# First six projection tiles taken chunk by chunk from eleven loads, with new orders on three engines

## What was changed

The first loads are cut from six into eleven: the first left weights as 128 output columns (64 KB) and the remaining 256, x's first chunk as two halves of 256 tokens, and every later chunk of weights and of x by itself, in order of use. TensorE takes the first six tiles chunk by chunk, so that all six fill during the third chunk; before, they filled one after another over the last two chunks together. The warm-up has 15 matmuls for 17. The orders of TensorE, ScalarE and VectorE are changed throughout, one pair of calls of GpSimd too; sizes and the number of later matmuls stay. The diff, cut to what the prediction speaks of:

```diff
-WARM_UP = 17
+WARM_UP = 15
...
-FIRST_WEIGHTS = [(0, LEFT), (0, RIGHT), (1, LEFT), (2, LEFT), (1, RIGHT), (2, RIGHT)]
+FIRST_WEIGHTS = [(0, LEFT, 0, P), (0, LEFT, P, H), (0, RIGHT, 0, H), (1, LEFT, 0, H), (1, RIGHT, 0, H),
+                 (2, LEFT, 0, H), (2, RIGHT, 0, H)]
+
+
+def weights_ready(chunk, side, oc=HC - 1):
+
+    return max(i for i, (c, k, first, _) in enumerate(FIRST_WEIGHTS)
+               if c == chunk and k == side and first <= oc * P) + 1
+
+
+def first_x_part(i):
+
+    return (0, slice(i * TOK // 2, (i + 1) * TOK // 2)) if i < 2 else (i - 1, slice(0, TOK))
 
...
 TILES = [
-    ("m", 0, 0), ("m", 0, 1), ("m", 0, 2), ("m", 0, 3), ("m", 0, 4), ("m", 0, 5), ("lin", 0), ("lin", 1),
-    ("lin", 2), ("lin", 3), ("m", 1, 0), ("m", 1, 1), ("lin", 4), ("m", 1, 2), ("m", 1, 3), ("m", 1, 4),
-    ("m", 1, 5), ("lin", 5), ("ht", 0, 0), ("ht", 0, 1), ("ht", 0, 2), ("lin", 6), ("lin", 7), ("m", 2, 0),
-    ("m", 2, 1), ("m", 2, 2), ("m", 2, 3), ("m", 2, 4), ("lin", 8), ("m", 2, 5), ("lin", 9), ("ht", 1, 0),
-    ("ht", 1, 1), ("ht", 1, 2), ("lin", 10), ("lin", 11), ("m", 3, 0), ("m", 3, 1), ("m", 3, 2),
-    ("m", 3, 3), ("m", 3, 4), ("m", 3, 5), ("lin", 12), ("lin", 13), ("lin", 14), ("lin", 15),
+    ("m", 0, 0), ("m", 0, 1), ("m", 0, 2), ("m", 0, 3), ("m", 0, 4), ("m", 0, 5), ("lin", 0),
+    ("lin", 2), ("lin", 1), ("lin", 3), ("m", 1, 0), ("m", 1, 1), ("lin", 4), ("m", 1, 2), ("m", 1, 3),
+    ("m", 1, 4), ("m", 1, 5), ("lin", 5), ("ht", 0, 0), ("ht", 0, 1), ("ht", 0, 2), ("lin", 7),
+    ("lin", 6), ("m", 2, 0), ("m", 2, 1), ("m", 2, 2), ("m", 2, 3), ("m", 2, 4), ("m", 2, 5),
+    ("lin", 9), ("lin", 8), ("ht", 1, 0), ("lin", 10), ("ht", 1, 1), ("ht", 1, 2), ("lin", 11),
+    ("m", 3, 0), ("m", 3, 1), ("m", 3, 2), ("m", 3, 3), ("m", 3, 4), ("m", 3, 5), ("lin", 12),
+    ("lin", 13), ("lin", 14), ("lin", 15),
...
-            sp.dma_start(raw_w[0][LEFT][:, 0], w_feat[0, LEFT, :, 0]).then_inc(w0_landed[LEFT][0], DMA)
-            sp.dma_start(x_in[0][:, 0], x_feat[0, :, 0]).then_inc(x0_landed[0], DMA)
-            sp.dma_start(raw_w[0][RIGHT][:, 0], w_feat[0, RIGHT, :, 0]).then_inc(w0_landed[RIGHT][0], DMA)
-            sp.dma_start(x_in[0][:, 1:HC], x_feat[0, :, 1:HC]).then_inc(x0_landed[1], DMA)
-            for k in (LEFT, RIGHT):
-                sp.dma_start(raw_w[0][k][:, 1:HC], w_feat[0, k, :, 1:HC]).then_inc(w0_landed[k][1], DMA)
+            def first_weights(i):
+                c, k, first, last = FIRST_WEIGHTS[i]
+                sp.dma_start(raw_w[0][k][:, c, first:last], w_feat[0, k, :, c, first:last])\
+                  .then_inc(w0_landed[i], DMA)
+
+            def first_x(i):
+                c, columns = first_x_part(i)
+                sp.dma_start(x_in[0][:, c, columns], x_feat[0, :, c, columns]).then_inc(x0_landed[i], DMA)
+
+            first_weights(0)
+            first_x(0)
+            first_x(1)
+            first_weights(1)
+            first_weights(2)
+            first_x(2)
+            first_weights(3)
+            first_weights(4)
+            first_x(3)
+            first_weights(5)
+            first_weights(6)
...
             def project_first():
 
-
-                pe.wait_ge(w0_hi_done, FIRST_WEIGHTS.index((0, LEFT)) + 1)
-                for half in range(2):
-                    pe.wait_ge(x0_hi_done, half + 1)
-                    for oc in range(HC):
-                        first_part(LEFT, oc, 0, 0, half)
-                pe.wait_ge(w0_lo_done, FIRST_WEIGHTS.index((0, LEFT)) + 1)
-                for oc in range(HC):
-                    first_part(LEFT, oc, 0, 2)
-                pe.wait_ge(x0_lo_done, 1)
-                for oc in range(HC):
-                    first_part(LEFT, oc, 0, 1)
-                pe.wait_ge(w0_hi_done, FIRST_WEIGHTS.index((0, RIGHT)) + 1)
-                for part in (0, 1):
-                    for oc in range(HC):
-                        first_part(RIGHT, oc, 0, part)
-                pe.wait_ge(w0_lo_done, FIRST_WEIGHTS.index((0, RIGHT)) + 1)
-                for oc in range(HC):
-                    first_part(RIGHT, oc, 0, 2)
-
                 for side in (LEFT, RIGHT):
                     for oc in range(HC):
-                        for hc in range(1, HC):
-                            if oc == 0:
-                                pe.wait_ge(w0_hi_done, FIRST_WEIGHTS.index((hc, side)) + 1)
-                                pe.wait_ge(x0_hi_done, hc + 2)
-                            first_part(side, oc, hc, 0)
-                            if oc == 0:
-                                pe.wait_ge(x0_lo_done, hc + 1)
-                            first_part(side, oc, hc, 1)
-                        for hc in range(1, HC):
-                            if oc == 0:
-                                pe.wait_ge(w0_lo_done, FIRST_WEIGHTS.index((hc, side)) + 1)
-                            last = first_part(side, oc, hc, 2)
-                        last.then_inc(tile_full, 1)
+                        pe.wait_ge(w0_hi_done, weights_ready(0, side, oc))
+                        if side == LEFT and oc == 0:
+                            for half in range(2):
+                                pe.wait_ge(x0_hi_done, half + 1)
+                                first_part(LEFT, 0, 0, 0, half)
+                        else:
+                            first_part(side, oc, 0, 0)
+                        pe.wait_ge(w0_lo_done, weights_ready(0, side, oc))
+                        first_part(side, oc, 0, 2)
+                        if oc == 0:
+                            pe.wait_ge(x0_lo_done, 1)
+                        first_part(side, oc, 0, 1)
+                for side in (LEFT, RIGHT):
+                    pe.wait_ge(w0_hi_done, weights_ready(1, side))
+                    pe.wait_ge(x0_hi_done, 3)
+                    for oc in range(HC):
+                        first_part(side, oc, 1, 0)
+                    pe.wait_ge(x0_lo_done, 2)
+                    for oc in range(HC):
+                        first_part(side, oc, 1, 1)
+                    pe.wait_ge(w0_lo_done, weights_ready(1, side))
+                    for oc in range(HC):
+                        first_part(side, oc, 1, 2)
+                for side in (LEFT, RIGHT):
+                    pe.wait_ge(w0_hi_done, weights_ready(2, side))
+                    pe.wait_ge(x0_hi_done, 4)
+                    for oc in range(HC):
+                        first_part(side, oc, 2, 0)
+                        if oc == 0:
+                            pe.wait_ge(x0_lo_done, 3)
+                        first_part(side, oc, 2, 1)
+                        if oc == 0:
+                            pe.wait_ge(w0_lo_done, weights_ready(2, side))
+                        first_part(side, oc, 2, 2).then_inc(tile_full, 1)
...
             project_first()
             linear(0)
+            linear(2)
             linear(1)
-            linear(2)
             scores(0)
             scores(1)
+            linear(3)
             scores(2)
             scores(3)
-            linear(3)
+            project(1, 0)
             context(0)
-            context(1)
-            project(1, 0)
             project(1, 1)
             linear(4)
+            context(1)
             project(1, 2)
+            project(1, 3)
             context(2)
             context(3)
-            project(1, 3)
             project(1, 4)
             project(1, 5)
...
             def first_weights_high(i):
-                c, kind = FIRST_WEIGHTS[i]
-                act.wait_ge(w0_landed[kind][min(c, 1)], DMA)
-                nc.scalar.activation(w_hi[:, 0, kind, c], raw_w[0][kind][:, c], ACT.Copy)\
+                c, kind, first, last = FIRST_WEIGHTS[i]
+                act.wait_ge(w0_landed[i], DMA)
+                nc.scalar.activation(w_hi[:, 0, kind, c, first:last], raw_w[0][kind][:, c, first:last], ACT.Copy)\
                   .then_inc(w0_hi_done, 1)
...
             first_weights_high(1)
             first_weights_high(2)
             first_weights_high(3)
+            first_weights_high(4)
+            first_weights_high(5)
+            first_weights_high(6)
             m_high(0, 0)
-            first_weights_high(4)
+            first_linear_high()
             m_high(0, 1)
-            first_weights_high(5)
-            first_linear_high()
-            second_x_high(0)
             m_high(0, 2)
             m_high(0, 3)
             m_high(0, 4)
+            second_x_high(0)
+            m_high(0, 5)
             hlin_high(0)
-            m_high(0, 5)
+            second_weights_high(LEFT)
             hlin_high(1)
             second_x_high(1)
+            exponent(0)
+            second_x_high(2)
             hlin_high(2)
-            second_x_high(2)
-            exponent(0)
             attention_high(0)
...
+            attention_high(8)
             hlin_high(14)
-            attention_high(8)
             root_table()
             hlin_high(15)
             squares(14)
             output(11)
             ln_root(7)
```

(301 more changed lines are left out.)

7 lines of the change are left out of this document (3 added, 4 removed).

## The program it belongs to

```python
for l in range(L):
    m_left = jnp.einsum('bsh,oh->bso', h, W_left[l])
    m_right = jnp.einsum('bsh,oh->bso', h, W_right[l])
    u_left = jnp.einsum('bih,bjh->bij', h, m_left) / temper
    u_right = jnp.einsum('bih,bjh->bij', h, m_right) / temper
    u = u_left * adj_tri + u_left * diag_mask + u_right * jnp.swapaxes(adj_tri, 1, 2)
    delta_exp_u = jnp.exp(u) * adj
    attention = delta_exp_u / (jnp.sum(delta_exp_u, axis=2, keepdims=True) + 1e-10)
    h_lin = jnp.einsum('bsh,oh->bso', h, W_lin[l]) + b_lin[l]
    ctx = jnp.matmul(attention, h_lin)
    h = jax.nn.relu(_layer_norm(ctx, ln_a[l], ln_b[l]))
x = _layernorm(x + h)
```

## Baseline

| | before |
|---|---|
| time, median of 3 runs | 124.61 us (124.57 to 125.61) |
| profiled execution, slowest core (core 3) | 133.6 us |
| profiled execution, core 5 | 122.2 us |
| TensorE matmul busy (core 3) | 121.9 us, 91% |
| VectorE busy (core 3) | 87.8 us, 66% |
| ScalarE busy (core 3) | 66.8 us, 50% |
| granted TensorE clock, cores 0 to 3 / cores 4 to 7 (median) | 0.858 / 0.972 |

### One profiled run, no edit

The page is one execution under the profiler, slowest core; times in us unless marked ns, Lnnn a source line. Parts: engine busy times, 40 slices in busy tenths (PEclk is TensorE's granted clock), DMA queues, the critical chain, the costliest instruction groups (busy, mean ns, idle before and its releaser), DMA issues.

```text
span 133.6 us, 1701 instructions; the slowest of 8 cores (120.3 to 133.6 us)
## 1 busy us (share of the span) xinstructions
PE 121.9 (91%) x598; PEld 111.2 (83%) x598; DVE 87.8 (66%) x223; ACT 66.8 (50%) x138; POOL 9.8 (7%) x28
## 2 busy tenths in 40 slices
PE   6996999999999999999999999999999999999200
PEld 6965889999898889999888899999888889998100
DVE  0546646966967858195997533286697763888981
ACT  3113814544556243981155135861835355678971
POOL 2000000000020300000020200000201030060020
PEclk9998888888888888888888888888888888888865
DMA  3899999700000000700060000000000000200206
GB/s 97 198 278 334 396 332 301 181 27 0 0 2 0 5 0 2 234 2 0 0 235 5 0 0 0 0 0 0 5 0 0 2 0 0 118 0 0 118 0 236
DMA packets 3751, 10.38 MB, mean 78 GB/s; under 512 B 544, under 2 KB 1568, under 8 KB 3744
## 3 DMA queue, kind: packets, MB, share of 16 engines
q1 hardware_dynamic: 3744, 10.29, 24.4%
HBM read 8.72 MB, written 1.57 MB: 77 GB/s over the span
## 4 chain that ended last, share of the span: by engine, by line
PE 82%; DMA 6%; DVE 4%; ACT 3%; SPq 1%; issue 1%; DVEq 0%
PE tile L343 17%; PE tile L344 17%; PE tile L342 17%; DMA z<-w_feat_dram 6%; PE u_bank L344 5%; PE u_bank L343 5%; PE u_bank L342 5%; PE tile L355 4%; PE c_bank L355 4%; PE tile L478 2%; PE c_bank L460 2%; PE c_bank L467 2%; PE c_bank L462 2%; DVE residual L992 1%; ACT L644 1%
## 5 line engine op out<-in xcount | busy, mean ns | idle before, releaser
L593 ACT ACTIVATE m_hi<-tile 128x512 fp32r<-128x512 f32 x21 | 12.5, 596 | 27.4 <-PE tile L344 25.3
L343 PE MATMUL tile<-ht_lo,w_hi 128*128 128x512 f32 x54 | 23.4, 433 | 0.0
L344 PE MATMUL tile<-ht_hi,w_lo 128*128 128x512 f32 x54 | 23.4, 433 | 0.0
L342 PE MATMUL tile<-ht_hi,w_hi 128*128 128x512 f32 x54 | 23.4, 433 | 0.0
L877 DVE TENSOR_TENSOR m_lo<-tile,m_hi 128x512 fp32r<-128x512 f32 x21 | 14.4, 686 | 12.2 <-ACT m_hi L593 12.1
L342 PE MATMUL tile<-w_hi,ht_hi 128*128 128x384 f32 x48 | 17.7, 368 | 0.0
L344 PE MATMUL tile<-w_hi,ht_lo 128*128 128x384 f32 x48 | 17.6, 368 | 0.0
L343 PE MATMUL tile<-w_lo,ht_hi 128*128 128x384 f32 x48 | 17.6, 367 | 0.0
L342 PE MATMUL u_bank<-m_hi,ht_hi 128*128 128x256 f32 x48 | 15.0, 312 | 0.0
L343 PE MATMUL u_bank<-m_lo,ht_hi 128*128 128x256 f32 x48 | 14.6, 304 | 0.0
L344 PE MATMUL u_bank<-m_hi,ht_lo 128*128 128x256 f32 x48 | 14.6, 304 | 0.0
(11 more groups left out here) (105 smaller groups left out, 217.6 us busy)
## 6 DMA issues: line engine op xcount, KB each, us to landing
residual<-x_tok_dram SPq DMA_DIRECT2D x2, 768.0 KB, 5.0
residual<-w_feat_dram SPq DMA_DIRECT2D x2, 576.0 KB, 15.5
out_dram<-residual SPq DMA_DIRECT2D x3, 384.0 KB, 2.4
adj<-adj_pair_dram SPq DMA_DIRECT2D x2, 512.0 KB, 12.5
z<-w_feat_dram SPq DMA_DIRECT2D x2, 384.0 KB, 8.4
x_in<-x_feat_dram SPq DMA_DIRECT2D x1, 768.0 KB, 12.6
hlin<-w_feat_dram SPq DMA_DIRECT2D x1, 576.0 KB, 11.5
x_in<-w_feat_dram SPq DMA_DIRECT2D x1, 576.0 KB, 15.2
```

What stands on the lines that cost most here:

```text
L342: nc.tensor.matmul(dst, lhs_hi, rhs_hi, start=first, stop=False)
L343: nc.tensor.matmul(dst, lhs_hi, rhs_lo, start=False, stop=False)
L344: return nc.tensor.matmul(dst, lhs_lo, rhs_hi, start=False, stop=last)
L593: nc.scalar.activation(m_hi[:, t % HC, t // HC, :], place(key)[:], ACT.Copy)\
```

## Measured

Change in run time: -0.57%.

The change makes the kernel faster by about half a per cent: 123.77 us (median of 16 runs, 123.21 to 124.41) against 124.59 us (123.69 to 125.99). The ratio is 0.9943, 95% interval 0.9919 to 0.9966, that is 0.7 us. In the profiled execution the cores took 119.4 to 121.3 us.

A forecast was written before the change was run, and what follows sets the result against it. TensorE was taken to bound the kernel, with gains only in its few idle stretches. Start 0.6, second chunk 0.9 and first scores 0.4, less 0.6 in the tail, gave 1.3 us, so 123.3 us, range 122.1 to 124.7 us.

The forecast's parts named there:

- the most likely single outcome: Whole kernel: faster by over 1% had chance 0.50, within 1% 0.42, slower by over 1% 0.08.
- the sum: Whole kernel: 0.6 + 0.9 + 0.4 - 0.6 = 1.3 us gained, so 123.3 us.
- the start: TensorE's first matmuls: smaller first loads gain 0.6 us, chunks landing in order of use 0.9 us for the second chunk.
- the wait ahead of the scores: First scores' 0.8 us wait for a projection's low part: may shrink; half counted, 0.4 us gained.
- the tail: End of kernel: last squares go behind the output's squares, last root behind one more output pass; 0.6 us lost.
- The middle: Middle slices, TensorE busy throughout on core 5: new orders can gain nothing there, only open gaps.
- The 1.5 us: Before the first scores: the gains of 0.6 us at the start and 0.9 us for the second chunk, taken together.

## Review

### Why the range held although three steps of the prediction were off

Forecast was 123.3 us, in a range of 122.1 to 124.7 us, and a gain of 1.3 us; measured were 123.77 us and, by the ratio to the kernel before of 0.9943, a gain of 0.7 us. The range held, but the most likely single outcome was given as faster by over 1%, and the measured gain is within 1%. That the sum came near is in good part luck: the start was priced too high, the wait ahead of the scores too low, and the tail with the wrong sign.

The main cause of the measured gain is the new order behind and just ahead of the last matmul. It shortens the stretch from the last matmul to the end from 9.0 to 8.2 us (means), 0.6 us of which the whole kernel keeps, and with the old orders of that part alone put back into the changed kernel the ratio to the kernel before was 0.9994 (0.9970 to 1.0018): nothing was left. What the changed kernel gains ahead of the tail, by the wait that is gone ahead of the scores and on some cores at the start, it spends at TensorE's lower clock on others. Step by step:

- The middle, said to be full and to have nothing to give: right. From 30 to 40 us TensorE is busy for all 10.00 us, before and after. From the first scores to the last matmul's end it took 87.6 us on the cores of before that had no wait ahead of the scores (4 and 7), and 87.9 to 88.1 us after, so the new orders even cost about 0.4 us there, 0.15 of them in the tail's orders.
- The tail, predicted to lose 0.6 us because the last squares go behind the output's squares and the last root behind one more output pass: wrong, and in sign too, as the stretch behind the last matmul got 0.8 us shorter. This step priced only the delays and held the inputs' times fixed. In the same orders VectorE does a residual pass ahead of the last context's operand and a mean before the last matmul ends; so ScalarE's output squares start 0.2 us before the last matmul ends and not 0.6 us after it, the three output passes are done by the time that the root's input is ready (last pass ends at 117.48 us, root at 117.51 us on core 5), and the last two stores no longer queue behind each other. The price is 0.15 us by which the last matmul ends later, so that 0.6 us are left.
- The start, predicted to gain 0.6 us and 0.9 us: wrong. No core waits for the second chunk any longer, but the time did not follow. With 15 warm-up matmuls four of eight cores stayed at 1.2 GHz until 9.1 to 10.6 us, at 0.43 us for each matmul of 512 columns and not 0.23 us. They began the first `lin` tile at 19.95 to 20.45 us, later than cores 4 to 7 of the kernel before (19.0 to 19.8 us). The slowest core sets the time, so the gain of the others is lost in nearly every run. With 19 warm-ups in the same kernel the ratio to before was 0.9836 (0.9790 to 0.9882) and all 48 core spans lay in 119.6 to 120.5 us. The prediction took two warm-up matmuls away and priced no risk to the clock.
- The same step was too high even without the clock. The 1.5 us were read from one core, the one of cores 4 to 7 with the most idle time between warm-up and first `lin` tile: they had 1.2, 1.5, 1.2 and 0.2 us of it before, and all eight still had 0.2 to 1.2 us after, mostly waiting for x's cast. The four cores that rose early began the first `lin` tile 0.8 us sooner than cores 4 to 7 before (means 18.6 and 19.4 us), the eight cores with 19 warm-ups 0.5 us sooner (18.9 us).
- The wait of 0.8 us for the low part of a projection, read as that of the first scores and counted at half: the direction was right and the size too small. It is gone on all eight cores (4.68 to 4.81 us from the first `lin` tile to the scores, 4.68 to 5.91 us before). What waited was the third `lin` tile, for the bank that a finished projection still held. ScalarE stood 5.4 us in front of the second x load with that projection's copy behind it in its list; the lines are ScalarE's, VectorE's and TensorE's on core 5 before:

```profile
15.00 1.16 ACT L569 ACTIVATE w_hi<-hlin 128x1152 fp32r<-128x1152 f32 x1
21.56 0.63 ACT L574 ACTIVATE ht_hi<-x_in 128x512 fp32r<-128x512 f32 x1 [5.40 <-DMA x_in<-x_feat_dram]
22.10 0.58 ACT L593 ACTIVATE m_hi<-tile 128x512 fp32r<-128x512 f32 x1
...
22.71 0.69 DVE L877 TENSOR_TENSOR m_lo<-tile,m_hi 128x512 fp32r<-128x512 f32 x1 [5.16 <-ACT m_hi L593]
...
23.45 0.44 PE L342 MATMUL tile<-w_hi,ht_hi 128*128 128x384 f32 x1 [0.79 <-DVE m_lo L877]
```

  The new order puts the load's copy behind three projections. No run moved that copy by itself, so that it is this call that removes the wait is read from the trace; that the later orders as a whole remove it is shown, since with them and the old loads all eight cores need 4.68 to 4.77 us. The wait costs more than its 0.8 us: behind it several matmuls of the first scores start 0.2 to 0.35 us apart and not 0.12, and from the first `lin` tile to the last matmul cores 5 and 6 of before needed 94.0 and 94.1 us where cores 4 and 7 needed 92.4 and 92.3. Those two were the slowest of the four (spans of 122.2 and 123.0 us).
- Loads against orders: with the loads and first tiles alone the kernel took 125.04 us (ratio 1.0023), with the later orders alone and 17 warm-ups 123.56 us (ratio 0.9902). The parts do not add up, because only the slowest core counts: the tail's orders alone shorten every core's tail by 0.8 us, yet gave only a ratio of 0.9975 (0.9941 to 1.0009), with the wait ahead of the scores left on the slowest core (1.5 us in its profile). By differences of these ratios the tail's orders are worth 0.3 us alone and 0.6 us in the changed kernel, and the orders ahead of them 0.9 us with the old loads and 0.4 us with the new; each ratio is known to 0.2 to 0.4%, so these are estimates.

What stays open: which cores rise late. Idle time behind the warm-up and between the first real matmuls does not decide it: in the changed kernel the early cores 2, 4, 6 and 7 stood idle there for 0.35 to 1.2 us and the late cores 0, 1, 3 and 5 for 0.21 to 0.7 us, and with 17 warm-ups a core that stood idle for 1.10 us rose early (120.2 us) and one that stood idle for 0.71 us rose at 10.8 us (121.7 us). That more warm-up matmuls make late cores rarer is shown; the rule behind it was not isolated.

### What to carry to other kernels

Count a shorter warm-up as a risk to the clock, not as saved filler: look at the spacing of the first real matmuls on every core, and where the slowest of eight counts, look at the spread as well as the mean. In a tail, follow each moved pass back to its inputs; an order that delays a pass can be paid for by the same order bringing its input forward. When a change mixes transfers with orders, run each half alone before crediting either.

### What was not expected of the hardware

- The granted clock reads 1.00 while matmuls run at half rate. Busy us by engine, granted clock and DMA on core 0 after, in a stretch in which the spacing is 0.43 us:

```profile
5.00:10.00 5.00, 5.00 (x12) 3.67 (x13) 3.45 (x7) 1.85 (x4) 0.00 (x0) 1.00 0.96 266
```

  The low level can be read here from the count: 12 matmuls in 5.00 us, where the next 5.00 us of the same core have 21. The Trainium skill (TensorE: Matmul & The Clock Gate, Seeing it yourself) warns that trace events of this clock have been observed to be unreliable; this stretch, whose granted clock does not fit its spacing, agrees.
- The device time is longer than the slowest core's span by an amount that differs from kernel to kernel: 1.8 us before, 2.5 us after, 1.8 us with the loads alone, 1.9 us with 17 warm-ups, 2.4 us with 19 (medians over runs). So the slowest span fell by 1.7 us (123.1 to 121.4 us, medians over runs of which those before are from the first set of experiments), and the time by 0.7 us. The lower values go mostly with the kernels whose cores differ more from each other, but not with 17 warm-ups, where they differ less than in the changed kernel. So a gain read from spans is not a gain in time. No run here shows how the starts of the cores lie to each other, and this stays open.
